# Probability-times-value products of the windowed attention: from three fp16 products per head to one fp32 product in a column quarter of the array

## The chip, the cores and the metric

The kernel runs on one core of a Trainium2 chip. The metric is the device time of one execution in microseconds, the median of several runs. Before the change it is 1734.52 us (three runs, 1733.13 to 1738.36). The engines are named as in the profile: PE (TensorE, with PEld for its weight loads), DVE (VectorE), ACT (ScalarE), POOL (GpSimd), SP (SyncE).

## The reference

x is [4, 512, 128] in fp32. A half step of a feed-forward part (attention with sinks, then 32 experts with 4 chosen per token) is added, then a middle part, then the second half step. The change lies in the middle part alone. There, with xn the normalised rows, 16 heads of 8 numbers and a window of 128 keys:

```
q, k, v = split(xn @ Wqkv + bqkv)                    # 16 heads, 8 numbers each
scores  = q . k / sqrt(8)   over the 128 keys of the query's block and the 128 of the block before it
mask    = (s >= r + 1) & (s <= r + 128)              # the first block: own keys only, s <= r
out     = softmax(scores) . v                        # the products that are changed
swa     = out @ Wp + bp
```

Beside it stands a causal linear attention of the same rows (features elu + 1.0001, running sums over the rows), whose output goes through Wo_s; the two are added and go through Wo. Then come a residual and an MLP.

## The kernel before, in words

The stage is `window_and_linear` (L1264 to L1928). It treats the four sequences b = 0..3 one after another. For each there is a part `products(b, tail)` and a part `pairs(b)`. Every engine has its own list of instructions in a fixed order, and semaphores alone tie the lists together; the order of the calls in each engine's list is the order of the work.

`products` makes q, k and v of the sequence: four matmuls `tokens` give v and the rows of the linear attention, eight matmuls `channels` give q and k; ACT (`highs`, L1713) and DVE (`split`, L1442) write them to fp16 parts; DVE adds the biases (`token_rows`, L1426 and L1427) and makes features (L1434, L1437). What is left of the sequence before (its block 3) is finished in between: `turn_y`, `merge`, `project`, `add_proj`.

`pairs` runs over 32 steps n: four blocks of 128 queries, in each eight pairs of heads. In block 0 a head has 128 keys, in blocks 1 to 3 it has 256. A step is, by engine:

- PE: waits until the probabilities of pair n are there (this is also what frees the bank of scores), then `score(n + 2)` (mask L1848, two heads L1850), `turn(n)` (the probabilities of pair n are transposed, two or four fp32 transposes, L1863), in three steps of eight a piece of the linear attention (`sum_piece`, L1891 and L1892), and `mix(n - 2)`, the products with v (L1878).
- DVE: `row_max(n + 1)` (L1487), `multiply` (L1503) if a piece is due, `part_probs(n - 1)` (L1494), `reduce_piece` (L1510), once per block `outs` (L1520 to L1526: 1/denominator and the normalised rows of both attentions), and once `add_proj` (L1451). Near the end of a sequence it also does `statistics` and `rows_norm` of the next.
- ACT: `exps(n)` (L1740, two heads), `round_probs(n - 1)` (L1751), once per block `copy_y` and `copy_m`.

The products with v are made of fp16 parts: ACT rounds the transposed probabilities to fp16 (`p_high`), DVE subtracts to get the rest (`p_low`), v has been parted likewise (`va_high` by ACT, `va_low` by DVE, L1473, once per sequence, between `features` and `pairs`), and each head and each 128 keys take three small products:

```
for i, (p, vv) in enumerate(((p_high, va_low), (p_low, va_high), (p_high, va_high))):
    last = pe.matmul(win_out[:, head * AW:(head + 1) * AW], p[:, n % 3, h * nk + j, :], vv[at], ...)
```

The probabilities are the stationary operand (128 x 128) and v the moving one (9 columns: 8 numbers and a 1, which yields the denominator), so the output stands with the queries on the partitions. A pair takes 12 such products in blocks 1 to 3 and 6 in block 0.

POOL, in the meantime, gathers and adds up rows of the experts and makes the outer products of the linear attention (L1598, L1607, L1610). SP moves the keys of each sequence to their place (`place`).

Of the kernel before, what the change touches and what calls it, by code (L numbers as in the profile page):

```python
# [12 lines left out]
F16 = mybir.dt.float16  # L13
# [1250 lines left out]
def window_and_linear(nc, g, S):  # L1264
# [6 lines left out]
    with ExitStack() as ctx:  # L1271
# [30 lines left out]
        floor = sb("floor", [P, 2 * D])  # L1302
# [11 lines left out]
        va_high = sb("va_high", [P, BPS, AH, AW], F16)  # L1314
        va_low = sb("va_low", [P, BPS, AH, AW], F16)
        p_high = sb("p_high", [P, 3, 4, P], F16)
        p_low = sb("p_low", [P, 3, 4, P], F16)
# [14 lines left out]
        fenced, va_rounded, va_parted, centred = (S("l_" + n) for n in ("fenced", "va_rounded", "va_parted", "centred"))  # L1332
# [3 lines left out]
        p_rounded, p_parted, mixed = (S("l_" + n) for n in ("p_rounded", "p_parted", "mixed"))  # L1336
# [5 lines left out]
        CHAIN, NLINK = 12, BPS  # L1342
# [4 lines left out]
        NEXT_STATS, NEXT_NORM, NEXT_TURN = 29, 31, 32  # L1347

# [12 lines left out]
        def pair_heads(pr):  # L1361

            j, up = pr % 4, pr // 4
            return j, 2 * up, (8 * up + j, 8 * up + 4 + j)

        with nc.Block() as block:
            @block.vector
            def _(dve):
# [45 lines left out]
                def rows_norm(b):  # L1414
                    dve.tensor_tensor(hn[:, :, :], g.x[:, bass.DynSlice(b * BPS, BPS), :],
                                      mean[:, :].unsqueeze(2).broadcast_to([P, BPS, D]), ALU.subtract).then_inc(centred, 1)
# [13 lines left out]
                def features(b, blk):  # L1430
# [3 lines left out]
                    dve.tensor_scalar(floor[:, :], z_tok[:, blk % 2, :], LIN_ONE - 1.0, LIN_ONE - 1.0, ALU.add, ALU.max).then_inc(floored, 1)  # L1434
                    dve.wait_ge(exped, b * BPS + blk + 1)
                    dve.wait_ge(floored, b * BPS + blk + 1)
                    dve.scalar_tensor_tensor(feat[:, blk, :], exps_tok[:, blk % 2, :], 1.0, floor[:, :], ALU.min, ALU.add).then_inc(featured, 1)  # L1437
# [15 lines left out]
                def products(b, tail):  # L1453
                    token_rows(b, 0)
                    token_rows(b, 1)
                    split(b, 0)
                    split(b, 1)
# [5 lines left out]
                    split(b, 4)  # L1463
                    if tail is not None:
                        add_proj(tail, BPS - 1)
                    split(b, 5)
# [5 lines left out]
                    dve.wait_ge(va_rounded, b + 1)  # L1472
                    dve.tensor_tensor(va_low[:, :, :, :], vv[:, :, 0], va_high[:, :, :, :], ALU.subtract).then_inc(va_parted, 1)  # L1473

                def pairs(b, last):
                    n_link = [0]

                    def link(ins):
                        n_link[0] += 1
                        ins.then_inc(chain, 1)  # L1480
                        dve.wait_ge(chain, b * CHAIN + n_link[0])

# [30 lines left out]
                    def outs(blk):  # L1513

                        i = blk % 2
                        dve.wait_ge(mixed, b * NP + (blk + 1) * PAIRS)
                        if blk >= 2:
                            dve.wait_ge(y_turned, b * BPS + blk - 1)
                        a = win_out[:, 0:AH * AW].rearrange("p (h e) -> p h e", e=AW)
                        link(dve.reciprocal(den[:, 0, :], a[:, :, AE]))  # L1520
                        dve.tensor_tensor(yy[:, i, 0, :].rearrange("p (h e) -> p h e", e=AE), a[:, :, 0:AE],
                                          den[:, 0, :].unsqueeze(2).broadcast_to([P, AH, AE]), ALU.mult).then_inc(w_out, 1)
                        dve.wait_ge(s_reduced, b * NM + (blk + 1) * PIECES)
                        link(dve.tensor_scalar(den[:, 1, :], nd[:, i, AE, :], 1e-6, None, ALU.add))
                        link(dve.reciprocal(den[:, 1, :], den[:, 1, :]))
                        dve.tensor_tensor(yy[:, i, 1, :].rearrange("p (h e) -> p h e", e=AE), nd[:, i, 0:AE, :].rearrange("p f h -> p h f"),  # L1526
                                          den[:, 1, :].unsqueeze(2).broadcast_to([P, AH, AE]), ALU.mult).then_inc(l_out, 1)

                    row_max(0)
                    for n in range(NP + 2):  # L1530
# [5 lines left out]
                        if 0 <= n - 1 < NP:  # L1536
                            part_probs(n - 1)
                        if done is not None:
                            reduce_piece(done)
                        if n >= PAIRS + 1 and (n - PAIRS - 1) % PAIRS == 0:  # L1540
                            outs((n - PAIRS - 1) // PAIRS)
                        if n >= PAIRS + 7 and n < NP and (n - PAIRS - 7) % PAIRS == 0:
                            add_proj(b, (n - PAIRS - 7) // PAIRS)
# [4 lines left out]
                    assert n_link[0] == CHAIN, n_link[0]  # L1548

# [18 lines left out]
                pairs(NB - 1, True)  # L1568
                add_proj(NB - 1, BPS - 1)
# [116 lines left out]
            def _(act):  # L1686
# [5 lines left out]
                def scale_rows(b):  # L1692
                    act.wait_ge(x_turned, b + 1)
                    act.activation(xT[:, :], misc[:, :], ACT.Identity, scale=c.col("g1"), bias=c.col("b1")).then_inc(x_ready, 1)
# [21 lines left out]
                def products(b, tail):  # L1716
                    token_exps(b, 0)
                    token_exps(b, 1)
                    highs(b, (0, 1))
                    if tail is not None:  # L1720
                        copy_y(tail, BPS - 1)
                    highs(b, (2,))
                    token_exps(b, 2)
                    highs(b, (3,))
                    if tail is not None:
                        copy_m(tail, BPS - 1)
                    highs(b, (4, 5, 6))
                    token_exps(b, 3)
                    highs(b, (7,))
                    act.activation(va_high[:, :, :, :], vv[:, :, 0], ACT.Copy).then_inc(va_rounded, 1)  # L1730

                def pairs(b, last):
# [11 lines left out]
                    def round_probs(n):  # L1744

                        blk = n // PAIRS
                        act.wait_ge(p_turned, b * NP + n + 1)
                        if n >= 3:
                            act.wait_ge(mixed, b * NP + n - 2)
                        m = 2 * keys(blk)  # L1750
                        act.activation(p_high[:, n % 3, 0:m // P, :], turned[n % 2][:, 0:m].rearrange("p (j q) -> p j q", q=P),  # L1751
                                       ACT.Copy).then_inc(p_rounded, 1)

                    for n in range(NP + 1):
                        if n < NP:
                            exps(n)
                        if n >= 1:
                            round_probs(n - 1)
                        m = n - PAIRS - 3
                        if n < NP and m >= 0 and m % PAIRS == 0:  # L1760
                            copy_y(b, m // PAIRS)
                        if n < NP and m >= 0 and m % PAIRS == 2:
# [17 lines left out]
            def _(pe):  # L1780
                pe.wait_ge(ones, 2)

                def turn_rows(b):
                    pe.wait_ge(normed, b + 1)
                    for j in range(BPS):
                        last = pe.transpose(misc[:, j * P:(j + 1) * P], hn[:, j, :], c.ident)
# [426 lines left out]
```

## Time and profile before

| | us |
|---|---|
| median of three runs | 1734.52 |
| lowest, highest | 1733.13, 1738.36 |
| the profiled execution | 1738.33 |
| its span, first to last instruction | 1736.3 |
| busy in the span: PE, DVE | 1215.2, 1176.4 |
| busy in the span: ACT, POOL | 813.8, 698.5 |
| the stage of this change, from 638 to 1003 in the span | 365 |

A row of the timeline gives start, duration, engine, line, operation, output<-input, sizes and a count, and in brackets the idle time before it with what ended it. The durations of PE's rows overlap, since its products are pipelined: what a product costs the queue is the distance from its start to the next start. The same holds, to a smaller degree, for DVE and ACT. "x2" stands for two instructions in a row that the view merges. A row by stretch gives the stretch, its length, and for PE, PEld, DVE, ACT and POOL the busy time with the number of instructions, then the granted TensorE clock as a share of full, the DMA share and GB/s.

### The profile page before, as it was taken

To read this page: it belongs to the slowest core of one execution; us is meant where nothing else is said; L and a number is where in the kernel's file an instruction comes from. 1 tells how busy PE (TensorE), PEld (TensorE's weight loads), DVE (VectorE), ACT (ScalarE), POOL (GpSimd) and SP (SyncE) were. 2 spreads that over 40 slices of the span, in tenths; PEclk is the share of its full clock that TensorE was granted. 3 is DMA by queue.
4 is the path that set the end of the run, shared out by engine and by line. 5 is a ranking of instruction groups with operands and counts; after the bars stand their busy time and mean duration, and the time that the engine had idled before them with its cause. 6 is when DMAs were issued, how large, how long until landed. Compare 5 with 4: busy or idle time off the path is not lost. (4 is left out here: it accounts for less than half of the span.)

```text
span 1736.3 us, 32903 instructions
## 1 busy us (share of the span) xinstructions
PE 1215.2 (70%) x10609; PEld 858.1 (49%) x10708; DVE 1176.4 (68%) x3034; ACT 813.8 (47%) x1981; POOL 698.5 (40%) x746
## 2 busy tenths in 40 slices
PE   3799989972688526877777855699999982678500
PEld 1465666662366414546464633465666662466400
DVE  4887878867555338788887854888888857655322
ACT  0565656652454215556564632465656652544200
POOL 1614142410477448282734000714142410477475
PEclk9899999995599958888898977899999985699855
DMA  3500000000143601010100000000000000143622
GB/s 105 182 2 2 2 2 2 1 2 25 34 103 96 60 24 31 7 30 9 25 13 13 2 0 1 1 2 1 2 2 2 1 2 25 41 97 98 60 53 65
DMA packets 59902, 53.03 MB, mean 31 GB/s; under 512 B 13426, under 2 KB 51956, under 8 KB 59764
## 3 DMA queue, kind: packets, MB, share of 16 engines
q0 software_dynamic: 10240, 20.99, 7.6%
q1 hardware_dynamic: 47588, 29.16, 5.7%
q8 instruction: 83, 1.36, 0.3%
q10 hardware_dynamic: 1936, 1.07, 0.2%
q14 instruction: 55, 0.45, 0.1%
HBM read 33.36 MB, written 15.73 MB: 28 GB/s over the span
## 5 line engine op out<-in xcount | busy, mean ns | idle before, releaser
L639 ACT ACTIVATE f_probs<-bank,f_neg_max 128x256 f32<-128x256 f32 (+1 forms) x512 | 200.8, 450 | 59.4 <-DVE f_neg_max L493 58.7
L584 POOL TENSOR_TENSOR f_y<-f_raw,f_scale 128x1024 f32<-128x1024 f32 x32 | 60.9, 1903 | 391.3 <-DVE f_scale L529 391.3
L1116 POOL DMA_INDIRECT f_tile_rows<-rows,f_tile_tokens x192 | 184.1, 959 | 51.6 <-issue 50.3
L500 DVE TENSOR_TENSOR f_p_low<-bank,f_p_high 128x512 f16<-128x512 f32 (+1 forms) x256 | 158.0, 617 | 45.8 <-ACT f_p_high L654 44.7
L778 PE MATMUL bank<-const,f_probs 128*128 128x128 f32 x896 | 154.1, 291 | 20.3 <-ACT f_probs L639 20.0
L493 DVE TENSOR_REDUCE f_neg_max<-bank 128x2 f32<-128x512 f32 (+1 forms) x256 | 155.9, 614 | 2.2 <-PE bank L762 2.2
L654 ACT ACTIVATE f_p_high<-bank 128x512 f16<-128x512 f32 (+1 forms) x256 | 140.8, 550 | 34.9 <-PE bank L778 32.3
L1200 DVE COPY f_tile_actT<-bank 128x128 f32<-128x128 f32 x192 | 56.0, 292 | 140.3 <-PE bank L1164 139.0
L797 PE MATMUL bank<-f_v_low,f_p_high 128*128 128x65 f16 x896 | 112.0, 198 | 35.7 <-DVE f_p_low L500 35.5
L1159 PE MATMUL bank<-w_up,f_tile_rowsT 128*128 x384 | 134.8, 435 | 0.0
L1184 ACT ACTIVATE f_tile_rowsT<-bank,col 128x128 f32<-128x128 f32 x192 | 70.6, 368 | 123.7 <-PE bank L1152 121.5
L1740 ACT ACTIVATE l_probs<-bank,l_neg_max 128x256 f32<-128x256 f32 (+1 forms) x256 | 100.5, 450 | 55.1 <-DVE l_neg_max L1487 54.6
L797 PEld LDWEIGHTS bank<-f_v_low,f_p_high 128*128 128x128 f16 x896 | 83.0, 98 | 75.4 <-DVE f_p_low L500 52.1
L778 PEld LDWEIGHTS bank<-const,f_probs 128*128 128x128 f32 x896 | 100.1, 146 | 24.6 <-ACT f_probs L639 24.5
L797 PE MATMUL bank<-f_v_high,f_p_low 128*128 128x65 f16 x896 | 110.7, 197 | 0.0
L797 PE MATMUL bank<-f_v_high,f_p_high 128*128 128x65 f16 x896 | 109.7, 195 | 0.0
L1152 PE MATMUL bank<-const,f_tile_rows 128*128 128x128 f32 x192 | 61.1, 318 | 65.7 <-DMA f_tile_rows<-rows,f_tile_tokens 56.7
L715 PE MATMUL bank<-f_hT,w_qk 128*128 128x512 f32 x160 | 87.8, 632 | 11.9 <-DVE f_rope_b L452 9.6
L1598 POOL TENSOR_TENSOR l_outer<-l_feat,l_vv 128x1152 f32<-128x1152 f32 x16 | 39.7, 2481 | 128.7 <-DVE l_feat L1437 128.7
L568 POOL TENSOR_TENSOR f_k_low<-f_rope_a,f_k_high 128x512 f16<-128x512 f32 x16 | 18.5, 1158 | 181.1 <-ACT f_k_high L625 181.1
L625 ACT ACTIVATE f_q_high<-f_rope_a 128x512 f16<-128x512 f32 x64 | 40.3, 630 | 103.5 <-POOL f_rope_a L576 91.2
L1487 DVE TENSOR_REDUCE l_neg_max<-bank 128x2 f32<-128x512 f32 (+1 forms) x128 | 78.5, 616 | 14.0 <-PE bank L1850 13.9
(298 smaller groups left out, 3695.3 us busy)
## 6 DMA issues: line engine op xcount, KB each, us to landing
expert_rows<-f_tile_y SPq DMA_DIRECT2D x192, 64.0 KB
w_up<-in_L_ffn_W_up SPq DMA_DIRECT2D x2, 2048.0 KB, 12.1
f_tile_rows<-rows,f_tile_tokens POOLq DMA_INDIRECT x192, 2.7
rows<-f_rms_rows SPq DMA_DIRECT2D x8, 256.0 KB, 2.6
l_own_a<-l_dup SPq DMA_DIRECT2D x16, 128.0 KB, 2.4
l_fetched_rows<-expert_rows,l_slots POOLq DMA_INDIRECT x64, 2.5
f_c_rows<-expert_rows,route_slot POOLq DMA_INDIRECT x64, 2.5
out_dram<-x SPq DMA_DIRECT2D x1, 1024.0 KB, 5.1
```

What stands on the lines that cost most here:

```text
L493: dve.tensor_reduce(at, scores[n % 4][:, 0:2 * w].rearrange("p (h k) -> p h k", h=2), AX.X, ALU.max, negate=True).then_inc(maxed, 1)
L500: dve.tensor_tensor(p_low[:, n % 2, 0:m // P, :], turned[n % 2][:, 0:m].rearrange("p (j q) -> p j q", q=P), p_high[:, n % 2, 0:m // P, :], ...
L639: last = act.activation(probs[:, n % 2, h, 0:w], scores[n % 4][:, h * w:(h + 1) * w], ACT.Exp, bias=neg[:, blk, col:col + 1])
L654: act.activation(p_high[:, n % 2, 0:m // P, :], turned[n % 2][:, 0:m].rearrange("p (j q) -> p j q", q=P), ACT.Copy).then_inc(p_rounded, 1)
L715: pe.matmul(ba[:, :], g.w_qk[:, ch, :], hT[:, :], start=True, stop=True)
L778: last = pe.transpose(turned[n % 2][:, at:at + P], probs[:, n % 2, h, j * P:(j + 1) * P], ident)
L797: last = pe.matmul(av[:, q * VW:(q + 1) * VW], p[:, n % 2, h * nk + j, :], vv[at], start=j == 0 and i == 0, stop=j == nk - 1 and i == 2)
L1116: pool.indirect_dma_start(out=rows[:, j, :], out_offset=None, in_=g.rows_dram, in_offset=bass.IndirectOffsetOnAxis(ap=idx[:, j:j + 1], axi ...
L1159: pe.matmul(b_up[(r8 - 1) % 2][:, 0:2 * DFF], rowsT[:, (r8 - 1) % 2, :], up, start=True, stop=True).then_inc(upped, 1)
L1184: act.activation(rowsT[:, r8 % 2, :], b_rows[r8 % 2][:, 0:P], ACT.Copy, scale=c.col("ffn_w")).then_inc(x_ready, 1)
L1487: dve.tensor_reduce(neg[:, blk, pr, :], scores[n % 2][:, 0:2 * w].rearrange("p (h k) -> p h k", h=2), AX.X, ALU.max, negate=True).then_inc ...
L1740: last = act.activation(probs[:, n % 2, h, 0:w], scores[n % 2][:, h * w:(h + 1) * w], ACT.Exp, bias=neg[:, blk, pr, h:h + 1])
```

## The change

Each head and each 128 keys take one product in fp32. v becomes the stationary operand, 32 columns of it from the head's first on (9 of them are the head's, the rest is ignored later), and the transposed probabilities in fp32 are the moving operand (128 columns). The output, 32 rows of 128 queries, goes to one of the four quarters of 32 partitions, so that four heads (a group of two pairs) stand in four column quarters of the array, each 128 x 32.

- `round_probs` and `part_probs` go. In their place one copy to fp32 per pair takes the transposed probabilities out of PSUM: pairs with even n by ACT (`copy_even`), with odd n by DVE (`copy_odd`), into a ring of four pairs.
- `mix` runs once for two pairs, in the odd steps n from 3 on, with 8 fp32 products in blocks 1 to 3 and 4 in block 0.
- The output of a block is transposed (heads on partitions), so it is turned back: ACT copies the bank (`unload`, 128 x 512), PE makes four fp32 transposes into `misc` (`turn_back`), and `outs` reads from there.
- The parting of v (`va_high`, `va_low`) goes. The pairs hold other heads (each pair has two neighbouring ones), with as many instructions in `score` as before.
- The finish of a block is two to four steps later: `turn_back` at n = 10, 18, 26, `outs` at 11, 19, 27, `turn_y` at 12, 20, 28, `merge`, `project` and `add_proj` after them. For block 3 `unload` comes after `scale_rows` on ACT's list, `turn_back` behind `channels` 0 of the next `products` on PE's, and `outs` between `split` 0 and `split` 1 on DVE's.
- `turn_rows` of the next sequence writes to another bank and waits for a `multiply` and no longer for `added`; the scratch tile `floor` lies in `hn`.

The core of the diff:

```
-        floor = sb("floor", [P, 2 * D])
+        floor = hn[:, 0:2, :].rearrange("p i d -> p (i d)")
...
+        probsT = sb("probs_T", [P, 4, 4, P])
+        winT = sb("win_T", [P, SEQ])
...
-            j, up = pr % 4, pr // 4
-            return j, 2 * up, (8 * up + j, 8 * up + 4 + j)
+            return pr // 2, (2 * (pr % 2), 2 * (pr % 2) + 1)
...
-                    def part_probs(n):
+                    def copy_odd(n):
                         m = 2 * keys(n // PAIRS)
-                        dve.wait_ge(p_rounded, b * NP + n + 1)
-                        dve.tensor_tensor(p_low[:, n % 3, 0:m // P, :], turned[n % 2][:, 0:m].rearrange("p (j q) -> p j q", q=P),
-                                          p_high[:, n % 3, 0:m // P, :], ALU.subtract).then_inc(p_parted, 1)
+                        dve.wait_ge(p_turned, b * NP + n + 1)
+                        if n >= 4:
+                            dve.wait_ge(mixed, b * NQ + (n - 4) // 2 + 1)
+                        dve.tensor_copy(probsT[:, n % 4, 0:m // P, :],
+                                        turned[n % 2][:, 0:m].rearrange("p (j q) -> p j q", q=P)).then_inc(copied_odd, 1)
...
+                    def unload(blk):
+                        act.wait_ge(mixed, b * NQ + (blk + 1) * PAIRS // 2)
+                        act.activation(winT[:, :], win_out[:, :], ACT.Copy).then_inc(unloaded, 1)
...
+                def turn_back(b, blk):
+                    pe.wait_ge(unloaded, b * BPS + blk + 1)
+                    if blk or b:
+                        pe.wait_ge(added, b * BPS + blk)
+                    for q in range(4):
+                        last = pe.transpose(misc[:, q * P:(q + 1) * P], winT[:, q * P:(q + 1) * P], c.ident)
+                    last.then_inc(tokened, 1)
...
-                        for h, head in enumerate(pair_heads(pr)[2]):
-                            for j in range(nk):
-                                at = (slice(None), blk - nk + 1 + j, head, slice(None))
-                                for i, (p, vv) in enumerate(((p_high, va_low), (p_low, va_high), (p_high, va_high))):
-                                    last = pe.matmul(win_out[:, head * AW:(head + 1) * AW], p[:, n % 3, h * nk + j, :], vv[at],
-                                                     start=j == 0 and i == 0, stop=j == nk - 1 and i == 2)
+                        for j in range(nk):
+                            rows = vv[:, blk - nk + 1 + j].rearrange("p s h e -> p (s h e)")
+                            for q in range(4):
+                                head = 4 * ck + q
+                                last = pe.matmul(win_out[32 * q:32 * q + 32, ck * P:(ck + 1) * P], rows[:, head * AW:head * AW + 32],
+                                                 probsT[:, (2 * m + q // 2) % 4, q % 2 * nk + j, :], start=j == 0, stop=j == nk - 1)
...
-                        if n >= 2:
-                            mix(n - 2)
+                        if n >= 3 and n % 2:
+                            mix((n - 3) // 2)
```

## Rows read from the trace of the kernel before

**Rows 1.** The page: span, and busy time with its share and instructions by engine.
```profile
span 1736.3 us, 32903 instructions
PE 1215.2 (70%) x10609; PEld 858.1 (49%) x10708; DVE 1176.4 (68%) x3034; ACT 813.8 (47%) x1981; POOL 698.5 (40%) x746
```

**Rows 2.** Busy time by stretch of sequence 1: blocks 1, 3, then products.
```profile
770.36:786.70 16.34, 14.69 (x170) 11.51 (x172) 14.15 (x29) 11.22 (x27) 13.68 (x24) 1.00 0.11 29
...
803.09:821.65 18.56, 12.46 (x151) 10.13 (x150) 16.16 (x50) 11.07 (x23) 0.00 (x0) 0.82 0.00 1
821.65:844.95 23.30, 14.48 (x38) 6.46 (x38) 18.29 (x31) 8.90 (x16) 12.84 (x6) 0.79 0.10 23
```

**Rows 3.** Timeline of PE, eight steps in block 2 of sequence 0.
```profile
700.36 0.39 PE L1848 MATMUL bank<-const_bf 128*128 128x512 bf16 x1 [0.79 <-ACT l_probs L1740]
...
700.80 0.60 PE L1863 MATMUL bank<-const,l_probs 128*128 128x128 f32 x4
701.24 0.81 PE L1891 MATMUL bank<-l_outer_before,const 128*128 128x384 f32 x2
...
702.53 0.17 PE L1878 MATMUL bank<-l_va_low,l_p_high 128*128 128x9 f16 x1
...
702.83 0.47 PE L1799 MATMUL bank<-l_yT,w_p 128*128 128x128 f32 x2
...
704.94 0.38 PE L1850 MATMUL bank<-l_own_a,l_dup 128*128 128x256 f16 x2 [0.26 <-ACT l_probs L1740]
...
707.86 0.39 PE L1848 MATMUL bank<-const_bf 128*128 128x512 bf16 x1 [0.34 <-ACT l_probs L1740]
...
714.58 0.39 PE L1848 MATMUL bank<-const_bf 128*128 128x512 bf16 x1 [0.18 <-ACT l_probs L1740]
...
716.92 0.38 PE L1850 MATMUL bank<-l_own_a,l_dup 128*128 128x256 f16 x2 [1.01 <-ACT l_probs L1740]
```

**Rows 4.** Timeline of DVE: steps of block 3, and `outs` of another sequence.
```profile
716.28 0.68 DVE L1487 TENSOR_REDUCE l_neg_max<-bank 128x2 f32<-128x512 f32 x1
716.88 0.55 DVE L1503 TENSOR_TENSOR l_prod<-bank,l_feat 128x384 f32<-128x384 f32 x1
717.34 0.68 DVE L1494 TENSOR_TENSOR l_p_low<-bank,l_p_high 128x512 f16<-128x512 f32 x1
...
786.70 0.26 DVE L1520 RECIPROCAL l_den<-bank 128x16 f32<-128x16 f32 x1 [1.29 <-PE bank L1878]
...
788.02 0.68 DVE L1487 TENSOR_REDUCE l_neg_max<-bank 128x2 f32<-128x512 f32 x1
```

**Rows 5.** Timeline of ACT, a rounding and the start that follows it.
```profile
775.19 0.60 ACT L1751 ACTIVATE l_p_high<-bank 128x512 f16<-128x512 f32 x1
775.67 0.85 ACT L1740 ACTIVATE l_probs<-bank,l_neg_max 128x256 f32<-128x256 f32 x2
```

**Rows 6.** Timeline of DVE around block 0 of sequence 1.
```profile
754.16 0.75 DVE L1473 TENSOR_TENSOR l_va_low<-l_vv,l_va_high 128x576 f16<-128x576 f32 x1
754.83 0.74 DVE L1487 TENSOR_REDUCE l_neg_max<-bank 128x2 f32<-128x256 f32 x2
...
765.22 0.68 DVE L1487 TENSOR_REDUCE l_neg_max<-bank 128x2 f32<-128x512 f32 x1
```

**Rows 7.** Timeline of PE: the sink attention's scores, in halves of the rows.
```profile
199.89 0.38 PE L757 MATMUL bank<-const_bf 128*128 128x512 bf16 x1
200.20 0.28 PE L762 MATMUL bank<-f_k_high,f_q_low 64*128 64x256 f16 x2
...
200.76 0.27 PE L762 MATMUL bank<-f_k_high,f_q_high 64*128 64x256 f16 x2
200.97 0.20 PE L797 MATMUL bank<-f_v_low,f_p_high 128*128 128x65 f16 x1
```

**Rows 8.** Timeline of PE between two sequences, last products and first token matmul.
```profile
821.10 0.21 PE L1878 MATMUL bank<-l_va_low,l_p_high 128*128 128x9 f16 x1
...
822.18 1.22 PE L1807 MATMUL bank<-w_tok,l_xT 128*128 128x512 f32 x1 [0.56 <-ACT l_xT L1694]
```

More of the change, by code:

```diff
@@ L1456, in products @@
                     split(b, 0)
+                    if tail is not None:
+                        outs(tail, BPS - 1)
                     split(b, 1)
@@ L1568, in _ @@
                 pairs(NB - 1, True)
+                outs(NB - 1, BPS - 1)
                 add_proj(NB - 1, BPS - 1)
@@ L1742, in exps, with copy_even @@
                         last.then_inc(probed, 1)
-                    def round_probs(n):
-                        blk = n // PAIRS
+                    def copy_even(n):
                         act.wait_ge(p_turned, b * NP + n + 1)
[L1748 to L1754, printed above, removed]
+                        if n >= 4:
+                            act.wait_ge(mixed, b * NQ + (n - 4) // 2 + 1)
+                        m = 2 * keys(n // PAIRS)
+                        act.activation(probsT[:, n % 4, 0:m // P, :], turned[n % 2][:, 0:m].rearrange("p (j q) -> p j q", q=P),
+                                       ACT.Copy).then_inc(copied_even, 1)
+                    def unload(blk):
+                        act.wait_ge(mixed, b * NQ + (blk + 1) * PAIRS // 2)
+                        act.activation(winT[:, :], win_out[:, :], ACT.Copy).then_inc(unloaded, 1)
+                    for n in range(NP + 3):
                         if n < NP:
                             exps(n)
[L1757 to L1760, printed above, removed]
+                        if 0 <= n - 1 < NP and n % 2:
+                            copy_even(n - 1)
+                        if n > PAIRS and n % PAIRS == 2:
+                            unload(n // PAIRS - 1)
+                        m = n - PAIRS - 5
+                        if m >= 0 and m % PAIRS == 0:
                             copy_y(b, m // PAIRS)
-                        if n < NP and m >= 0 and m % PAIRS == 2:
+                        if m >= 0 and m % PAIRS == 2:
                             copy_m(b, m // PAIRS)
@@ L1841, in score @@
                         blk, pr = divmod(n, PAIRS)
[L1842 removed]
+                        ck, quarters = pair_heads(pr)
                         if n == 0:
@@ L1848, in score @@
                         pe.matmul(bank[:, 0:2 * w], c.ident_bf, c.first if blk == 0 else c.h("band_x"), start=True, stop=False)
-                        for h in range(2):
-                            last = pe.matmul(bank[:, h * w:(h + 1) * w], dup[:, QA, ck + h, blk * P:(blk + 1) * P],
-                                             own_a[:, j, ck + h, (blk + 1) * P - w:(blk + 1) * P], start=False, stop=h == 1)
+                        for h, j in enumerate(quarters):
+                            last = pe.matmul(bank[:, h * w:(h + 1) * w], dup[:, QA, ck, blk * P:(blk + 1) * P],
+                                             own_a[:, j, ck, (blk + 1) * P - w:(blk + 1) * P], start=False, stop=h == 1)
                         last.then_inc(scored, 1)
@@ L1925, in _ @@
                 pairs(NB - 1, True)
+                turn_back(NB - 1, BPS - 1)
                 turn_y(NB - 1, BPS - 1)
```

131 lines of the change are left out of this document (65 added, 66 removed).

## The prediction

> **What bounds the kernel now.** I read the page's busy shares first: PE 70%, DVE 68%, nothing else above half [rows 1]. Such shares are averages over a dozen stages, so the next view was the busy time by stretch inside the stage of the change. A block of eight pairs takes 16.34 us, and in it PE is busy for 14.69 and DVE for 14.15 [rows 2]: the two are nearly tied, and the reader should see that neither alone explains the period. The last block of a sequence takes 18.56, since DVE also does the next sequence's statistics, and `products` 23.30 [rows 2].
>
> Third comes the order of time on PE, taken from start to start. A step costs 0.44 us for the scores (700.36 to 700.80), 0.44 for four transposes (to 701.24), 1.29 for a piece of the linear attention (to 702.53) and 0.30 for the twelve small products with v (to 702.83) [rows 3]. From step 4 of one block to step 4 of the next is 16.34 us too. In it PE stands still four times, each time for the exponentials: 0.26, 0.34, 0.18 and 1.01, together 1.8 in brackets, about 2.0 if the drawn-out ends of the small products are left out [rows 3]. So **PE has about 14.35 us of work in 16.34**. The long gap is DVE's doing: once per block `outs` waits 1.29 us for the last products and then takes 1.32 us before the next row maximum starts [rows 4].
>
> DVE has eight row maxima and eight subtractions at 0.60 each, three multiplies and three reductions at 0.46, `outs` 1.32 and one addition of 0.2: 4.8 + 4.8 + 2.8 + 1.5 = 13.9 us [rows 4]. ACT's rounding costs 0.48 from start to start [rows 5]; its busy 11.22 of 16.34 [rows 2] leaves room.
>
> **The change, part by part.**
>
> *DVE and ACT, per block.* DVE loses eight subtractions and gains four copies of the same 512 columns out of PSUM, which I price like them at 0.60: 13.9 - 2.4 = 11.5 us. (Bounds: a copy can hardly be dearer than the two-operand form it replaces, and if it were free DVE would be at 9.1.) ACT loses four of eight roundings (1.9) and gains one unload of 512 columns (0.48): lighter too. Both end far below PE's work, so nothing they lose is worth more than PE's 2.0 us of gaps. That is the ceiling of the gain per block unless PE's own work shrinks.
>
> *PE, per block, apart from mix.* Eight times 0.30 goes: -2.4. `turn_back`, four fp32 transposes of the same shape, adds 0.44. The rest stays, so 14.35 - 2.4 + 0.44 = **12.4 us plus four times the new mix**.
>
> *The new mix, the disputed price.* It is 8 fp32 products with 128 moving columns. In this trace one fp32 matmul of the code is two instructions in a row (L1799, one call, shows x2 [rows 3]); the two 384-column instructions of L1891 and the two of L1892 take 1.29, so 0.32 each, and 128 columns are then 0.107 each. The transposes agree (0.44 for four). Hence 16 instructions of 0.107 and these bounds:
> - one after another: 16 x 0.107 = 1.71 us;
> - four at a time: 4 x 0.107 = 0.43 us.
>
> Whether parts of the array work at the same time can be read from the sink attention: its scores run in halves of the rows, 12 instructions of 256 columns in six pairs, and from the first to the sixth pair there is 0.56 us, 0.112 per pair [rows 7]. 256 columns take 0.107 at the granted full clock of 2.4 GHz (the 384 columns of fp32, passed twice, took 0.32), so both halves run together. I take the same for column quarters. But there the code alternates the halves instruction by instruction. Here each product is two instructions for the *same* quarter, and the quarters alternate only after both. With starts in program order the second instruction of a head waits 0.107 for the first, the next head's first starts beside it, and its second waits again. So two run at a time: 8 x 0.107 + 0.107 = **0.96 us**.
>
> *Changing the array's shape.* Before the halves PE starts the mask of 512 columns (0.213 of streaming) and the first half only 0.31 after it: 0.10 extra. After the last pair the next full-array product starts 0.21 later instead of 0.11: 0.10 again [rows 7]. So each mix pays 0.2 more (bounds: 0, and 0.34, if each change waits out a product's 0.17 us [rows 3]). I take 0.2, as it is measured on the nearest case: **mix = 1.16 us**, against 0.61 for two pairs now. The Trainium skill ("TensorEngine Tiling (Array Packing)", Key Properties) says that changing the tiling mode drains the engine, which speaks against this change; by the rows the drain is worth 0.2 x 4 = 0.8 us a block, by a full product's length each way 1.4.
>
> *Block sum.* 12.4 + 4 x 1.16 = 17.0 us of PE work, more than the whole period of today. DVE and ACT then have slack, mixes (odd steps) and pieces (mostly even steps) alternate, and `outs` no longer stands between the last products and the next maximum, because PE's turning back comes a step ahead of it. I leave 0.3 us of gaps: 17.3 - 16.34 = +1.0 us for each of 12 blocks, **+12**. The break-even mix is 0.9 us. Block 3 fits in: its statistics remain, they now overlap more of PE's work, but its last two mixes run at a lower clock (0.82 on average in that stretch [rows 2]).
>
> *Block 0.* 10.4 us for eight pairs (754.83 to 765.22 [rows 6]) against some 6.7 of PE work (per pair half of 0.88, half of 0.30, and three half pieces): it waits on chains. The new mix there is 5 x 0.107 + 0.2 = 0.74 against 0.30 for two pairs, so PE's work rises to 8.4, still below 10.4; and the subtraction that waits for ACT's rounding goes. Bounds: -1.5 and +1. I take -0.7: **-3 for four sequences**.
>
> *Between sequences.* The parting of v goes from ahead of the first maximum: -0.67 each (754.16 to 754.83 [rows 6]). Against it: the last mix stands between the turned rows and the first token matmul. Today the products start at 821.10 and the token matmul at 822.18, released by ACT after 0.56 idle [rows 8]; if the clock stands at its lower level of 1.2 GHz here (its mean over the stretch before is 0.82 of full [rows 2]), the new mix costs 0.96 x 2 + 0.2 = 2.1, so the matmul starts at about 823.2, +1.0. And `outs` of block 3, today in DVE's wait before the first token rows, stands between two `split`s on DVE's list in `products`, where DVE is busy 18.29 of 23.30 [rows 2]: +1.3, bounds 0 and +2 (queued behind it are the splits, thus the keys' move and the first scores). That is 1.6 at three boundaries, -0.67 for the first sequence, and after the last block the unload (0.48 and its wait), the turning back (0.44) and the longer mix lie bare: +2. **Together +6**.
>
> *Sum.* +12 - 3 + 6 = +15 us. Against the profiled execution, 1738.33 (span 1736.3 and 2.0 around it), that is 1753; its time was 3.8 above the median of the runs, so I state 1749 for the median.
>
> **The rivals.**
>
> *Four at a time (the other side).* If the engine starts all four quarters side by side, whether since the second instruction of a head doesn't hold up the next head or since quarters are fed separately, mix is 0.43 + 0.2 = 0.63, below the break-even of 0.9. PE's work is then 14.9, gaps 0.5: -0.9 x 12 = -11; block 0 -1.5 x 4 = -6; boundaries +2. That is -15: **1720**. For it: today's halves do run together [rows 7]. Against it: two instructions in a row for one quarter. The skill's "TensorE: Matmul & The Clock Gate" (Part 3) reports 2.38 times for three column tiles and 3.07 times for four row tiles, each in one stream of 512 columns; 1.71 / 3.07 = 0.56 for the mix would be an estimate by that page. The same part says that matmuls start and end strictly in program order, which is what my two at a time rests on.
>
> *Free change of shape (no change).* If column quarters cost no drain and the chains of block 0 shorten by their bound, blocks are 12.4 + 3.9 + 0.3 - 16.34 = +0.2, +3 in all, block 0 -6, boundaries +4: +1, **1736**. For it: the drain is known for halves of the rows only.
>
> *One after another (it does not do what it says).* mix = 1.71 + 0.2 = 1.9, PE's work 20.0, +4.0 x 12 = +48, block 0 about 0, boundaries +8: +56, **1790**. For it: no row of today shows a column quarter. Against it: the halves.
>
> **How the numbers follow.** Two at a time: 0.50, with a range of its own from 1738 to 1760. Four at a time: 0.24. Free change: 0.16. One after another: 0.10. A measurement of this kernel can tell about 0.3%, 5 us, from no change. Faster gets nearly all of the second case and some of the third, 0.27; the same gets most of the third and the low end of the first, 0.17; slower 0.56. The range must reach well into the faster case and may leave out the serial one: 1718 to 1768.
>
> **What would show it.** The timeline of PE in block 1: eight fp32 products of form 128*32 in two-instruction steps, from the first start of a mix to the next product 0.95 to 1.2 us (forecast), 0.6 (four at a time) or 1.9 (serial). Starts of the four heads 0.107 apart say two at a time. PE's gaps should fall below 0.5 a block, DVE's busy time to about 11.5, and the period of a block rise to 17.3. Wrong would be a period below 16.3, or gaps on PE that stay at 2 us, which would mean a chain that I have not seen. Behind the stage nothing should move.

## The result and the profile after

The changed kernel takes 1714.62 us (median of 4 runs, 1711.86 to 1715.92) against 1736.44 for the kernel before in the same session (4 runs, 1733.13 to 1740.18): ratio 0.9878, 95% interval 0.9859 to 0.9896, so 21 to 22 us faster. The forecast of 1749 had the wrong sign, and the time lies 3 us below the range. The rival "four at a time" (1720) is the case that came. The profiled execution took 1715.92, with a span of 1714.1.

The page of the changed kernel, span and busy time by engine (answers to [rows 1]):

```profile
span 1714.1 us, 32179 instructions
PE 1228.5 (72%) x10323; PEld 844.0 (49%) x10324; DVE 1142.5 (67%) x2966; ACT 792.8 (46%) x1929; POOL 696.9 (41%) x746
```

PE is busy for 13.3 us *more* than before, in a span 22.2 shorter. DVE lost 33.9. So the time came out of PE's waiting. The busy time by stretch of the changed kernel, sequence 1, says where (answers to [rows 2]; stretch and length, then busy time of PE, PEld, DVE, ACT and POOL, granted clock, DMA share, GB/s). The first three are from a start of `outs` to the next, blocks 1 and 2 among them; the last is a whole sequence, from first row maximum to first row maximum:

```profile
767.88:783.11 15.23, 14.96 (x145) 10.66 (x144) 12.39 (x24) 9.88 (x24) 12.65 (x23) 1.00 0.11 27
783.11:798.00 14.89, 14.89 (x145) 10.66 (x144) 11.96 (x24) 9.71 (x23) 7.38 (x12) 1.00 0.06 14
798.00:817.81 19.81, 16.09 (x123) 10.28 (x121) 13.94 (x46) 10.09 (x19) 0.00 (x0) 0.83 0.01 2
749.80:835.00 85.20, 71.12 (x550) 45.90 (x550) 65.68 (x146) 47.33 (x108) 47.69 (x60) 0.90 0.08 20
```

Block 2 now takes 14.89 and PE is busy for all of it; block 1 takes 15.23, since PE still waits 0.34 in it. A block took 16.34 with 14.69 busy [rows 2]. The timeline of PE in block 2 has no bracket, so no idle time, from 783.88 to 799.3, where [rows 3] shows four waits. Its mix and its turning back (start, us, engine, line, tile; a start minus the start before it is the price of a step):

```profile
783.35 0.60 PE L1881 MATMUL bank<-const,l_probs 128*128 128x128 f32 x4
783.88 0.64 PE L1898 MATMUL bank<-l_probs_T,l_vv 128*32 128x128 f32 x16
784.45 0.39 PE L1866 MATMUL bank<-const_bf 128*128 128x512 bf16 x1
...
797.37 0.60 PE L1802 MATMUL bank<-const,l_win_T 128*128 128x128 f32 x4
797.80 0.38 PE L1866 MATMUL bank<-const_bf 128*128 128x512 bf16 x1
```

The transposes at 783.35 end their streaming 0.44 later, at 783.79 (turning back shows the same 0.43 from start to start). The first of the 16 instructions of the mix starts at 783.88, the next full product at 784.45: 0.67 us for the mix, 0.10 of it on entry. How many of the 16 run together is seen when the busy time of that one line is asked for in narrow stretches; the number in brackets is how many of its instructions are in flight:

```profile
783.90:784.00 0.10, 0.10 (x4) 1.00 0.00 0
784.04:784.11 0.07, 0.07 (x8) 1.00 0.00 0
```

Four in the first tenth, from starts 0.007 apart; the next four start from 784.01 and the two further waves from 784.12 and 784.23. The eight in the second line are the first wave's drawn-out ends beside the second wave. So the waves are 0.107 to 0.11 apart, four in all: 0.43 of streaming, 0.10 on entry and about 0.14 on leaving.

The whole stage of the change, from its first operation to its last addition, is 637.50 to 1002.33 before and 638.58 to 982.72 after: 364.8 against 344.1, so 20.7 of the 22.2 us. Inside it a sequence takes 85.1 to 85.3 where it took 90.1 to 91.0, and what follows the last sequence's first row maximum 62.45 where it took 66.47. Split at the row maxima that both kernels issue (of pairs 0, 8, 12, 20, 28 of sequence 1, then pair 0 of the next):

| stretch of sequence 1 | before | after | difference | forecast |
|---|---|---|---|---|
| 0 to 8 (block 0) | 10.39 | 10.17 | -0.2 | -0.7 |
| 8 to 12 (first half of block 1) | 8.53 | 6.54 | -2.0 | +0.5 |
| 12 to 20 | 16.39 | 15.02 | -1.4 | +1.0 |
| 20 to 28 | 16.34 | 14.89 | -1.45 | +1.0 |
| 28 to the next 0 (second half of block 3, products) | 38.47 | 38.58 | +0.1 | about +2 |

The gain of a block falls in its first half. Before, `outs` started at 770.36, between the maxima of pairs 10 and 11; now it starts behind that of pair 12. From 12 to 16 the changed kernel is 0.6 slower (7.50 to 8.10), so block 1 as a whole gains 1.4. The last row is that of sequence 1; behind sequences 0 and 2 the same stretch went from 39.75 to 38.47 and from 39.64 to 38.66.

### The profile page after: what moved, and what is told of

Read it like the earlier page. It is cut to its first block and busy times, and to the rows that moved or that the text cites. A ratio compares the mean times of both kernels' runs of the same rounds, so it can differ in the third digit from the quotient of the medians.

```text
span 1714.1 us, 32179 instructions
## 1 busy us (share of the span) xinstructions
PE 1228.5 (72%) x10323; PEld 844.0 (49%) x10324; DVE 1142.5 (67%) x2966; ACT 792.8 (46%) x1929; POOL 696.9 (41%) x746
## 5 line engine op out<-in xcount | busy, mean ns | idle before, releaser
L797 PEld LDWEIGHTS bank<-f_v_high,f_p_low 128*128 128x128 f16 x896 | 84.8, 99 | 2.9 <-issue 2.0
```

The costliest lines, as they stand in the source:

```text
L797: last = pe.matmul(av[:, q * VW:(q + 1) * VW], p[:, n % 2, h * nk + j, :], vv[at], start=j == 0 and i == 0, stop=j == nk - 1 and i == 2)
```

## The experiments

Two questions stood open. How do the column quarters run? And since PE's work did not shrink, what closed its gaps? Where no other base is named, a diff is against the changed kernel.

**One quarter for all heads.**

```
-  win_out[32 * q:32 * q + 32, ...], ..., start=j == 0, stop=j == nk - 1)
+  win_out[0:32, ...], ..., start=j == 0 and q == 0, stop=j == nk - 1 and q == 3)
```

> The changed kernel with all four heads of a group put into the first quarter of the array (and summed there, so the output means nothing); number, size and order of the products unchanged. Theory A, quarters run side by side: 16 instructions of 0.107 us one after another, a mix of 1.7 + 0.24 us for the change of shape, so the block period goes from 14.9 to about 12.2 + 4 x 1.95 = 20.0 us, and the kernel to about 1714.6 + 12 x 5.1 + 4 x 2 = 1784 us. Theory B, a product of 32 stationary columns is simply cheaper, wherever it stands: mix stays at 0.67 us and the time at 1715 us.

**The full array: 128 stationary columns in each product.**

```
-  win_out[32 * q:32 * q + 32, ...], rows[:, head * AW:head * AW + 32], ...
+  win_out[:, ...], rows[:, head * AW:head * AW + P], ...
```

> The changed kernel with 128 stationary columns instead of 32 and the output over all 128 partitions (the heads of a group are summed into each other, so the output means nothing). No change of the array's shape remains. Theory A: 16 instructions of 0.107 us, a mix of 1.71 us, period 12.2 + 6.8 = 19.0 us, kernel about 1714.6 + 12 x 4.1 + 4 x 1.5 = 1770 us; the difference from the run with one quarter is the price of changing the shape, 0.24 x 4 a block, some 14 us in all. Theory B, products with 32 columns are cheaper by their width: the same 1770 here. A theory in which the gain came from the shorter chains on DVE and ACT and not from the side by side running would have this kernel still at or below 1736 us.

Measured: 1775.64 and 1755.95 (one run each, beside 1734.09 for the kernel before: ratios 1.024 and 1.013). Mix and next product in the timeline of PE, first of the one-quarter kernel, then of the full-array one:

```profile
704.81 1.93 PE L1898 MATMUL bank<-l_probs_T,l_vv 128*32 128x128 f32 x16
...
706.67 0.39 PE L1866 MATMUL bank<-const_bf 128*128 128x512 bf16 x1
```

```profile
700.54 1.95 PE L1898 MATMUL bank<-l_probs_T,l_vv 128*128 128x128 f32 x16
702.33 0.38 PE L1866 MATMUL bank<-const_bf 128*128 128x512 bf16 x1
```

In one quarter the 16 instructions start 0.109 apart and the next product comes 1.86 after the first; with the entry it is 1.95. In the full array, where nothing changes shape, they are 0.112 apart and the mix is 1.79 (700.54 to 702.33). Per block, from the busy time by stretch, one quarter takes 20.05 (PE 19.72) and the full array 19.30 (PE 19.17), against 14.89: four mixes at 1.28 and 1.12 more are 5.1 and 4.5. Both totals stayed below what was expected. Of the full array's 10.0 us a sequence 8.4 come between the maxima of pairs 12 and 28; the rest of the sequence, which holds the other half of the mixes, gives 1.7 only. Why it shows less there was not tried. So without packing the change would have been 22 to 42 us *slower* than before: the products must lie side by side, and they do.

**Head by head: both key blocks of a quarter in a row.** This puts four instructions for one quarter in a row, then four for the next.

```
-  for j in range(nk): ... for q in range(4):
+  for q in range(4): for j in range(nk): ...
```

> The changed kernel with the two inner loops of mix exchanged: a head's two products (own keys and keys before) directly one after another, then the next head's, so four instructions of one quarter stand in a row. Same result. Theory A1, each quarter takes its instructions independently of the order across quarters: mix stays 0.67 us, time within 0.3% of 1714.6. Theory A2, instructions start in the order of the program and only the two of one fp32 product are dealt out alternately: the first head's second product waits for 0.107 x 2 and holds up the next head, so mix is at least 4 x 2 x 0.107 + some = 1.0 to 1.4 us, period 16 to 17.5, kernel 1727 to 1745 us.

Measured: 1715.88 (1714.67 to 1717.51), ratio 0.9895 (0.9878 to 0.9911), the changed kernel's within its interval. The timeline of PE of this kernel:

```profile
707.19 0.60 PE L1881 MATMUL bank<-const,l_probs 128*128 128x128 f32 x4
707.72 0.67 PE L1898 MATMUL bank<-l_probs_T,l_vv 128*32 128x128 f32 x16
708.31 0.39 PE L1866 MATMUL bank<-const_bf 128*128 128x512 bf16 x1
```

708.31 less 707.63 (the end of the transposes' streaming) is again 0.68 for the mix, and the starts lie in four waves of four (first wave from 707.716, last from 708.068). The order across quarters in the code has next to no price: 0.02 a mix, 14.97 for a block where it was 14.89. That little comes from the starts within a wave, which are 0.013 apart here and 0.007 in the changed kernel. This suggests that the instructions do not reach the engine in the same order in the two kernels; whether it takes instructions of other quarters past a waiting one, or the compiled program deals them out in part, no run here tells.

**Two quarters at a time: a mix of half the heads after each pair.**

```
-  if n >= 3 and n % 2:
-      mix((n - 3) // 2)
+  if n >= 2:
+      mix((n - 2) // 2, n % 2)      # quarters 2*half, 2*half + 1
```

> The changed kernel with mix once per pair of heads instead of once per two pairs: 8 instructions in two quarters (first and second, or third and fourth), twice as many changes of the array's shape. Same result. Theory A: four waves of 0.107 in two quarters each time, 0.43 + 0.24 = 0.67 us per pair instead of per two pairs, so 8 x 0.67 instead of 4 x 0.67 a block, +2.7 us: period 17.6, kernel about 1714.6 + 12 x 2.7 + 4 x 1 = 1751 us. If work and not the number of quarters counted, only the extra changes of shape would be paid: 4 x 0.24 = +1.0 a block, 1728 us.

Measured: 1745.21 (1742.05 to 1746.35), ratio 1.0058 (1.0041 to 1.0074), a block 17.77 with PE busy for 17.55, as the busy time by stretch shows:

```profile
774.78:792.55 17.77, 17.55 (x142) 11.84 (x144) 11.86 (x25) 9.78 (x23) 14.86 (x25) 1.00 0.12 30
```

A mix of two quarters costs 0.66 where the mask follows, and 0.71 to 0.77 where a product of 128 columns follows, which then takes longer itself; the mean of the eight is 0.70, about as much as one mix of four quarters: the waves count, not the instructions. Eight mixes for four are 8 x 0.70 - 4 x 0.67 = +2.9 a block, measured +2.9. This kernel is also what the prediction feared: products that run two at a time make the change slower than the kernel before. The way from the price of the mix to the length of a block was sound (12.2 + 8 x 0.70 = 17.8); the price was wrong.

**Both copies on DVE.** The copies of the even pairs move from ACT to DVE, so DVE's work is what it was before.

```
-  if 0 <= n - 1 < NP and n % 2 == 0:
+  if 0 <= n - 1 < NP:
       copy_odd(n - 1)
```

> The changed kernel with all copies of the transposed probabilities on DVE, none on ACT. Same result. DVE's work per block goes from about 11.5 back to 13.9 us, as before the change, while PE keeps its 14.8. Theory R, the gaps on PE went since DVE got lighter: they come back, the block period rises from 14.9 towards 16.4, and the kernel towards 1714.6 + 12 x 1.3 = 1730 us. Theory O, they went since DVE's normalisation of a block's rows no longer stands between the last products and the next maximum, and a pair's copy waits for nothing on ACT: period 14.9 to 15.2, kernel 1715 to 1719 us.

Measured: 1722.09 (1721.64 to 1723.55), ratio 0.9938 (0.9922 to 0.9955), some 10 us slower than with the shared copies (0.9878), though PE's work is the same. The busy time by stretch of this kernel, one block:

```profile
784.03:800.52 16.49, 14.71 (x142) 10.61 (x144) 15.39 (x28) 7.85 (x19) 6.90 (x12) 1.00 0.04 10
```

DVE stands at 15.39, and PE has gaps of 0.64, 0.50 and 0.60 again. (Ahead of the first and the third, the record of the mask is missing from the trace, so 0.22 of each is work.) Another block took 15.28, and those of the last sequence 15.06. So the gaps come back with DVE's load, up to 16.49 - 14.89 = 1.6 a block, but not in every block. The result lay between what the two theories expected, and so neither is the whole of it.

**Light DVE in the kernel before** (diff against the kernel before):

```
+  if n % 2:
+      dve.tensor_copy(p_low[:, n % 3, 0, 0:1], turned[n % 2][:, 0:1]).then_inc(p_parted, 1)
+      return
   dve.tensor_tensor(p_low[...], turned[...], p_high[...], ALU.subtract)
```

> The kernel before, with the subtraction that gives the low part of the probabilities done for even pairs alone (odd ones copy a single column, so their low part is missing in the result). DVE has 2.1 us less a block, PE the same products. Theory R: PE's gaps of 2.0 us a block fall to under 0.7, period from 16.34 to 14.5 to 15.0, kernel from 1734 to about 1716 us. Theory O: the normalisation still waits for the last products of the block and still holds up the next maximum, so at least 1.2 us of gaps stay: period 15.6 or more, kernel 1725 or more.

**One product in the kernel before** (diff against the kernel before):

```
-  enumerate(((p_high, va_low), (p_low, va_high), (p_high, va_high)))
+  enumerate(((p_high, va_high),))
```

> The kernel before, with one of the three products of each head and block of keys (high with high), the two corrections left out. PE has 8 x 0.20 = 1.6 us less a block, DVE and ACT the same. If PE's work set the period, it falls by 1.6 to 14.7 and the kernel to 1715 us. If DVE with its waits sets it, as both theories on PE's gaps have it, the period falls by 0.5 us at most and the kernel by 6 us at most: 1728 or more.

Measured: 1724.60 (1723.29 to 1727.64), ratio 0.9948 (0.9931 to 0.9964), and 1725.80 (1724.79 to 1727.32), ratio 0.9958 (0.9942 to 0.9975). Busy time by stretch, a block of the light-DVE kernel, then one of the one-product kernel:

```profile
783.55:799.01 15.46, 14.33 (x170) 11.43 (x172) 12.36 (x29) 11.10 (x27) 9.26 (x14) 1.00 0.08 20
```

```profile
783.49:799.23 15.74, 13.12 (x107) 9.90 (x108) 14.15 (x29) 11.08 (x27) 9.06 (x14) 1.00 0.07 18
```

1.8 us off DVE (14.15 to 12.36) takes 0.9 to 1.0 off the block; 1.6 off PE takes 0.6 and leaves PE idle for 2.6. Neither result is what one of the theories had expected: the light DVE gave more than O allows and less than R asks for, and one product gave 0.6 where 1.6 or at most 0.5 had been expected. The old block was a chain that runs through PE and DVE in turn, and neither engine's list alone set it. A light DVE alone gives half of PE's 2.0 us of gaps back.

**`outs` a step earlier.** DVE's once-per-block work goes from step PAIRS + 3 to PAIRS + 2 (in the kernel before it stood at PAIRS + 1, and waited for the products with v themselves).

```
-  if n >= PAIRS + 3 and (n - PAIRS - 3) % PAIRS == 0:
+  if n >= PAIRS + 2 and (n - PAIRS - 2) % PAIRS == 0 and n < NP + 2:
```

> The changed kernel with the normalisation of a block's rows one step earlier on DVE (n = 10, 18, 26), so that it waits for PE's turning back of the same step and stands ahead of the next row maximum, as it did before the change. Same result, same work on every engine. If the place of the normalisation is worth the part of PE's gaps that the light DVE alone did not close (1.0 us a block was left when DVE was made lighter in the kernel before), the gaps come back by 0.8 to 1.4 us in blocks 1 to 3: period about 16, kernel 1723 to 1731 us. If a light DVE is all that counts now that ACT is out of the pair's chain, 1713 to 1718 us.

Measured: 1736.15 (1734.26 to 1737.21, 11 runs) beside 1733.32 (15 runs) for the kernel before, ratio 1.0015 (1.0006 to 1.0024): the whole gain is gone. Of this kernel, the timeline of DVE, then that of PE (the gap of the block before and the gap behind the `outs` shown), then the busy time by stretch of a block of sequence 1:

```profile
715.67 0.26 DVE L1489 RECIPROCAL l_den<-bank 128x16 f32<-128x16 f32 x1 [1.50 <-PE bank L1802]
...
716.95 1.27 DVE L1503 TENSOR_REDUCE l_neg_max<-bank 128x2 f32<-128x512 f32 x2
```

```profile
702.12 0.39 PE L1866 MATMUL bank<-const_bf 128*128 128x512 bf16 x1 [2.31 <-ACT l_probs L1739]
...
718.56 0.39 PE L1866 MATMUL bank<-const_bf 128*128 128x512 bf16 x1 [1.48 <-ACT l_probs L1739]
```

```profile
789.67:806.46 16.79, 14.71 (x142) 10.66 (x144) 12.22 (x25) 9.72 (x23) 4.22 (x9) 1.00 0.01 2
```

`outs` waits 1.50 us for the turned-back rows (L1802) and the row maximum behind it starts 1.28 after that, 2.8 late in all; then two maxima run back to back (x2), so one was already due. PE waits for the exponentials that hang on it: 1.48 here, 2.31 in the block before, 1.83 in the block of the last row. PE's work and DVE's are the changed kernel's (busy 14.71 and 12.22; three instructions of PE are missing from the record), and that block is 1.9 longer. Others take 16.43 to 19.01. Gaps of 0.8 to 1.4 had been expected, so the direction was foreseen and the size was not. For comparison, the timeline of DVE in the changed kernel:

```profile
798.00 0.26 DVE L1489 RECIPROCAL l_den<-bank 128x16 f32<-128x16 f32 x1 [0.91 <-PE bank L1802]
799.29 0.68 DVE L1503 TENSOR_REDUCE l_neg_max<-bank 128x2 f32<-128x512 f32 x1
```

The wait is still there, 0.91, but it falls into the 3 us that DVE has to spare in a block (14.89 less 11.96), and PE does not notice.

**The changed kernel once more**, in the same session as the last and the next one:

> The changed kernel, unaltered, so that the next two can be set against it on the same chip. Expected 0.985 to 0.991 of the kernel before, 1712 to 1717 us.

Measured: 1711.10 (1707.56 to 1712.23), ratio 0.9874 (0.9859 to 0.9889); block 2 of each sequence 14.89 to 14.90.

**Two mixes together, every fourth step**, eight waves for one change of shape.

```
-  if n >= 3 and n % 2:
-      mix((n - 3) // 2)
+  mix of two heads' groups at n % 4 == 1; probsT a ring of 6
```

> The changed kernel with two mixes directly after one another, once for four pairs (steps 5, 9, 13 and so on), so that the array's shape changes half as often; the ring of copies holds six pairs instead of four, the copy of a block's output lies in the tile of the normalised rows, and a tile of POOL's in that of its gathered rows. Same result. A mix shows 0.67 us, of it 0.43 in four waves; the 0.24 for going in and out falls away twice a block: 0.48 us of 14.9, so the kernel is 12 x 0.48 = 5 to 6 us faster than the changed one, about 1709 us. Rival: the longer run without scores on PE (two mixes and a step) makes DVE late, or the four pairs' copies come late, and gaps of 0.5 us or more a block eat it: 1713 us or more.

Measured: 1711.99 (1709.97 to 1713.35), ratio 0.9874 (0.9859 to 0.9889): no gain. The timeline of PE of this kernel, two places:

```profile
786.96 1.08 PE L1898 MATMUL bank<-l_probs_T,l_vv 128*32 128x128 f32 x32
...
790.69 0.39 PE L1866 MATMUL bank<-const_bf 128*128 128x512 bf16 x1 [0.36 <-ACT l_probs L1739]
```

The pair of mixes costs about 1.11 from the end of the transposes to the next product where two single ones cost 1.34, so one change of shape is worth about 0.23, and two are saved per block: 14.89 - 0.46 leaves about 14.4 of work for PE (busy 14.27, with two masks missing from the record). But a wait of 0.36 for the exponentials has opened, or 0.5 counted by starts, and the block takes 14.94. With PE at 14.4 the chain is the bound again.

**The next sequence's statistics a step later.**

```
-  NEXT_STATS, NEXT_NORM, NEXT_TURN = 29, 31, 32
+  NEXT_STATS, NEXT_NORM, NEXT_TURN = 30, 31, 32
```

> The changed kernel with the statistics of the next sequence one step later on DVE (and their roots on ACT), behind the last row maximum instead of ahead of it. Same result. PE's wait of 3.7 us for the exponentials of the last pair goes; the turned rows of the next sequence come when they came, but the last mixes are done by then. Expected 0.3 to 1.2 us less at each of three boundaries: 1711 to 1714 us. Rival: ACT's two table loads for the roots now stand between the last copies and the next sequence's rows, and all is given back: 1714 to 1717 us.

Measured: 1712.50 (1711.33 to 1713.47), ratio 0.9881 (0.9864 to 0.9897), the changed kernel's. The sequences take 85.05, 85.35 and 85.36 (85.08, 85.20 and 85.27 without it). PE's wait has not gone, it has changed its cause: it now waits 4.68 us for the rows `hn` that the statistics lead to. The timeline of PE of this kernel:

```profile
808.38 1.12 PE L1793 MATMUL bank<-const,l_hn 128*128 128x128 f32 x4 [4.68 <-DVE l_hn L1418]
```

One step more or less for the statistics moves the wait from one to the other.

No version tried beats the changed kernel.

## Why the prediction was wrong

**The step that failed: "with starts in program order the second instruction of a head waits 0.107 for the first ... so two run at a time".** It gave 0.96 of streaming. The waves of four show 0.43, and head by head shows nearly the same (a mix of 0.68) with twice as many instructions of one quarter in a row. The Trainium skill ("TensorE: Matmul & The Clock Gate", Part 3) says that matmuls start and end strictly in program order; the prediction leaned on that rule for its two at a time. The mix of 0.67 is what four quarters give that do not hold each other up; the order in which instructions reach the engine is shown by no run, so the traces speak against the use made of the rule, not surely against the rule itself. The row of the sink attention, whose halves run together [rows 7], would have carried to four quarters as it stood.

**The mix as a whole** was put at 1.16 and is 0.67. The change of shape was right: 0.2 forecast from [rows 7], 0.24 measured, its entry 0.10 as there. Four mixes at 0.49 less are 2.0 us a block, of the 2.4 by which +1.0 missed -1.4. The break-even of 0.9 stood in the text, and the rival beyond it was worked out to 1720 but given 0.24. That rival had the mix right (0.63 against 0.67), but its 1720 came close in part by luck: it put the blocks at -11 where they gave about -17, and block 0 at -6 where it gave nothing.

**PE's other work** was put at 12.4 and is 14.89 - 4 x 0.67 = 12.2. Turning back is 0.43 to 0.44, as forecast.

**PE's gaps** were put at 0.3 in a block; they are 0 in block 2 and 0.34 in block 1. That explains most of the remaining 0.4 a block, with the 0.2 above. The reasons given for their closing hold, and the runs put prices on them: DVE's lighter list is worth about 1.0 (light DVE) and up to 1.6 (both copies on DVE), and the place of `outs` 1.9 (a step earlier). They don't add, since each alone can bring back most of the 2.0 in a block. (Two of the four waits in the reading of [rows 3], 0.26 and 1.01, hold a mask of 0.22 whose record is missing; counted from start to start, the four are still about 2.0, so the 14.35 stands.) The ceiling that the prediction set for the gain per block, PE's 2.0 us of gaps unless PE's own work shrinks, held: PE's work rose from 14.35 to 14.89, and the gain is 2.0 - 0.5 = 1.5.

**DVE** was put at 11.5 and is busy for 11.96, where the same sum for the kernel before lay 0.25 under its busy time too; the price of a copy, 0.60, was right. The changed kernel's groups by line and shape in the stage (count, then busy time and mean ns of one, then idle time before) and its timeline of DVE, 0.60 from one start to the next:

```profile
L1512 DVE COPY l_probs_T<-bank 128x512 f32<-128x512 f32 x48 | 32.7, 680 | 0.4 <-PE bank L1881 0.4
```

```profile
800.35 0.68 DVE L1512 COPY l_probs_T<-bank 128x512 f32<-128x512 f32 x1
800.95 0.54 DVE L1528 TENSOR_REDUCE l_num_den<-l_prod 128x48 f32<-128x384 f32 x1
```

**Block 0** was put at -0.7, with a bound of -1.5, and gained next to nothing. The timeline of DVE in the changed kernel, then that of the kernel before, which goes on from [rows 6]:

```profile
749.80 0.75 DVE L1503 TENSOR_REDUCE l_neg_max<-bank 128x2 f32<-128x256 f32 x2
...
759.97 0.68 DVE L1503 TENSOR_REDUCE l_neg_max<-bank 128x2 f32<-128x512 f32 x1
...
766.51 0.68 DVE L1503 TENSOR_REDUCE l_neg_max<-bank 128x2 f32<-128x512 f32 x1
```

```profile
773.75 0.68 DVE L1487 TENSOR_REDUCE l_neg_max<-bank 128x2 f32<-128x512 f32 x1
```

From its first row maximum to that of block 1 it takes 10.17 where it took 10.39. The mean of the four sequences is 10.17 against 10.20. The chains of block 0 did not get shorter with the subtraction gone, and PE's dearer mix did not lengthen them; which wait holds them no run tells.

**Between sequences** +1.6 was put at each boundary. The stretch from the maximum of pair 28 to the next sequence changed by -1.3, +0.1 and -1.0. It also holds the second half of block 3; the second halves of blocks 1 and 2 are 0.6 slower, so if block 3 is like them, the boundaries gave -1.9, -0.5 and -1.6, of which the parting of v had been put at -0.67. The mix at the lower clock costs 1.01, where 2.1 had been put, as the timeline of PE in the changed kernel shows:

```profile
808.10 1.08 PE L1881 MATMUL bank<-const,l_probs 128*128 128x128 f32 x4 [3.72 <-DVE l_probs_T L1512]
809.11 1.08 PE L1898 MATMUL bank<-l_probs_T,l_vv 128*32 128x128 f32 x16
810.12 1.12 PE L1793 MATMUL bank<-const,l_hn 128*128 128x128 f32 x4
...
811.60 1.08 PE L1898 MATMUL bank<-l_probs_T,l_vv 128*32 128x128 f32 x16
812.61 2.59 PE L1822 MATMUL bank<-w_tok,l_xT 128*128 128x512 f32 x4
```

It is 1.01 from start to start, twice. And most of the first is hidden: while it runs, DVE still makes the rows `hn` (until 809.73) that the transposes behind it (L1793) wait for. Only the second stands directly ahead of the token product. `outs` in `products` took 1.26 (817.81 to 819.07), as forecast. Which of the other terms is hidden was not tried. After the last block +2 was forecast; the tail from the last first maximum is 4.0 shorter, where its blocks alone give -0.1 and 3 x -1.4 = -4.2, which leaves some +0.3.

In sum: +12 for the blocks became about -17, -3 for block 0 became 0, and +6 for the rest became about -4. Four fifths of the miss lie in the blocks, most of it in the price of the mix; the rest lies in the boundaries, where the added terms did not show. Read by sequence, the three periods of a sequence lost 5.9, 4.9 and 5.6, the tail 4.0 and the start of the stage up to its first maximum 0.2 (the parting of v had been put at 0.67), which makes the 20.7 of the stage.

## What to carry to other kernels

Narrow fp32 products can be laid in four column quarters: their price is the number of waves of four plus one change of shape in and out, in both orders of the heads that were tried, so all four quarters must be filled by one group. And when an engine has gaps, ask first which once-per-block operation stands ahead of the next row maximum in another engine's list: here one step's difference in its place was worth as much as the whole change. A gain that rests on a disputed price should be given its break-even, and the chances of the cases beyond it weighed by the nearest row rather than by an argument on order.

## What the runs showed of the hardware

Products in four column quarters ran four at a time even with four instructions for the same quarter in a row in the code (mix 0.68, and 0.67 with two in a row, against 1.95 in one quarter and 1.79 in the full array). A change from 128 to 32 stationary columns and back costs 0.10 and about 0.14 at the full clock. The mean granted clock of the profiled execution did not move although PE's gaps closed: 0.857 before, 0.858 after.
